# Gated linear attention on one core: the values' projection moved into the bank of queries, keys and gates, and turned by TensorE afterwards

## The chip, the core and the metric

The kernel runs on one core of one Trainium2 chip. The metric is device time in microseconds (us) of one execution; lower is better. Everything is float32, apart from a few bf16 operands in the second phase, which the change doesn't touch.

## The reference, cut to what matters

The whole kernel is a decoder layer over x of 128 rows x 128 tokens x 256 features: gated linear attention, cross attention, and a feed-forward part over selected tokens. The change lies in the first, which computes, for the normalised input h of each row:

```python
q = h @ Wq + bq                      # 256 -> 64
k = sigmoid(h @ Wk + bk)             # 256 -> 64
g = sigmoid(h @ Wg + bg)             # 256 -> 64
v = h @ Wv + bv                      # 256 -> 64
# for each token t:
state = state * g_t[:, :, None] + k_t[:, :, None] * v_t[:, None, :]
out_t = einsum('bkv,bk->bv', state, q_t)
# then
x = x + (out @ Wo + bo)
```

## The kernel before, in words

The first phase (`gla_phase`) treats two rows of x as one unit, so there are 64 units. The recurrence over tokens is unrolled into matrix products: for six distances between tokens, scaled queries and keys are multiplied with each other, and the masked products weigh the values.

Five engines work on several units at once. Each has a `body(i, ...)` whose order is written out by hand, and which steps of different units share: in turn i a step marked `on(2)` works on unit i+2, `on(0)` on unit i, `on(-1)` on unit i-1. `run_skewed` unrolls the first turns and the last, and loops over the rest, two turns to a loop pass. Semaphores between the engines are the only other order; each engine keeps its own queue strictly in order.

In one turn the queues hold, in this order:

- TensorE (PE): `transposes(i+2)` (line 416, four transposes of the normalised input into psT), `levels(i)` (448, 56 small products into psL), `weighted(i-1)` (468, masked products times values, into psO), `project(i+2)` (427, 12 matmuls for queries, keys and gates, feature-major, into psP), `project_out(i-1)` (475, into psW), `values(i+2)` (436, four matmuls, token-major, into psV). The profile counts two instructions for each float32 matmul of 427, 436, 468 and 475.
- ScalarE (ACT): `norm_of(i+2)` (251), `queries_of(i+1)` (268), `place_near(i-1)` (276), `hT_of(i+2)` (282, psT to hT), `outputs_of(i-1)` (287), `gates_of(i+2)` (261, two sigmoids out of psP).
- VectorE (DVE): `stats_of(i+2)` (347), level 0 (340), `mean_of(i+2)` (355), level 1, `mask_of(i-1)` (362), level 2, `v_of(i)` (319, psV plus the bias b_v), level 3, `near_of(i-1)` (369), level 4, `residual_of(i-2)` (373), level 5, `gated_query_of(i+1)` (324).
- GpSimd (POOL): `rstd_of(i+2)` (212 to 217), `blocks_of(i+1)` (230 and 232).
- SyncE (SP): the loads of x, with the constants' loads (`load_consts`) behind the first one.

psP has one semaphore, `proj_ps`, which the last matmul of `project` raises. `gates_of(u)` waits for it. `norm_of(i+3)` stands behind `gates_of(i+2)` in ScalarE's queue, and `transposes(i+3)` waits for `norm_of(i+3)`.

Of the kernel before, what the change touches and what calls it, by code (L numbers as in the profile page):

```python
# [10 lines left out]
ALU = mybir.AluOpType  # L11
ACT = mybir.ActivationFunctionType
AX = mybir.AxisListType

P = 128
D = 256
DC = D // P
KV = 64
# [3 lines left out]
def need(eng, sem, value):  # L22

    if isinstance(value, int) and value <= 0:
        return
    eng.wait_ge(sem, value)
# [58 lines left out]
def gla_phase(nc, units, hbm, x_all, ident, load_after):  # L85
# [5 lines left out]
    with ExitStack() as ctx:  # L91
        sb = lambda name, shape, dt=F32: ctx.enter_context(nc.sbuf_tensor(name, shape, dt))
# [4 lines left out]
        w_qkg = sb("g_w_qkg", [P, 3, DC, KV])  # L97
        w_v = sb("g_w_v", [P, DC, KV])
        w_o = sb("g_w_o", [KV + 1, D])
        b_qkg = sb("g_b_qkg", [P, 3])  # L100
        b_v = sb("g_b_v", [P, 2, KV])
        level_mask = sb("g_level_mask", [P, NEAR_W + P])
        mhalf = sb("g_mhalf", [P, 2])

# [13 lines left out]
        fac = {h: sb(f"g_fac{h}", [P, 2, 2 * (P // h)]) for h in (1, 2, 4, 8, 16, 32)}  # L118
        AL = sb("g_AL", [P, 2, 2, NEAR_W + P])
        near = sb("g_near", [P, 2, 2, 32])  # L120
        v = sb("g_v", [P, 2, 2, KV])
        oT = sb("g_oT", [KV + 1, 2, 2, P])

# [26 lines left out]
        hT_ps = sem("g_hT_ps")  # L150
        hT_done = sem("g_hT_done")
        proj_ps = sem("g_proj_ps")
        v_ps = sem("g_v_ps")
        q_done = sem("g_q_done")
        gates_done = sem("g_gates_done")
# [10 lines left out]
        def load_consts(sp):  # L166
            sp.dma_start(ident[:], hbm["ident"]).then_inc(ident_dma, 16)
            for dst, src in (
                (w_qkg[:, 0], hbm["L0_attn_Wq"]), (w_qkg[:, 1], hbm["L0_attn_Wk"]),
                (w_qkg[:, 2], hbm["L0_attn_Wg"]), (w_v[:], hbm["L0_attn_Wv"]),  # L170
            ):
                sp.dma_start(dst, src.rearrange("(c p) n -> p c n", p=P)).then_inc(w_dma, 16)
            sp.dma_start(w_o[0:KV, :], hbm["L0_attn_Wo"]).then_inc(w_dma, 16)
            sp.dma_start(w_o[KV:KV + 1, :], hbm["L0_attn_bo"].rearrange("(a n) -> a n", a=1)).then_inc(w_dma, 16)
            sp.dma_start(b_qkg[:], hbm["attn_bias_cols"]).then_inc(w_dma, 16)
            for r in range(2):
                sp.dma_start(b_v[:, r, :], hbm["L0_attn_bv"].partition_broadcast(P)).then_inc(w_dma, 16)
            sp.dma_start(level_mask[:], hbm["level_mask"]).then_inc(w_dma, 16)
        NW = 10 * 16

        block = ctx.enter_context(nc.Block())

# [62 lines left out]
        def _(eng):  # L245
# [9 lines left out]
            def gates_of(u, parity):  # L255
                eng.wait_ge(proj_ps, u + 1)
                need(eng, L_ps, u - 1)
                need(eng, blk_done, 6 * (u - 1))
                need(eng, X_done, u - 1)
                for f in (2, 1):  # L260
                    last = eng.activation(X[:, parity, f * P:(f + 1) * P], psP[:, f * P:(f + 1) * P], ACT.Sigmoid, bias=b_qkg[:, f:f + 1])
                last.then_inc(gates_done, 1)

            def queries_of(u, parity):
                eng.wait_ge(proj_ps, u + 1)
                need(eng, L_ps, u - 1)
                need(eng, X_done, u - 1)
                eng.activation(X[:, parity, 3 * P:4 * P], psP[:, 0:P], ACT.Identity, bias=b_qkg[:, 0:1]).then_inc(q_done, 1)

            def place_near(u, parity):  # L270

# [6 lines left out]

            def hT_of(u, parity):
                eng.wait_ge(hT_ps, u + 1)  # L280
                need(eng, v_ps, u - 1)
                eng.activation(hT[:, parity], psT[:].rearrange("p (c b t) -> p c b t", c=DC, b=2), ACT.Copy).then_inc(hT_done, 1)

            def outputs_of(u, parity):
# [4 lines left out]
            def body(i, parity, on):  # L289
                other = 1 - parity  # L290
                if on(2):
                    norm_of(i + 2, parity)
                if on(1):
                    queries_of(i + 1, other)
                if on(-1):
                    place_near(i - 1, other)
                if on(2):
                    hT_of(i + 2, parity)
                if on(-1):
                    outputs_of(i - 1, other)  # L300
                if isinstance(i, int) and i == -2:
                    eng.wait_ge(w_dma, NW)
                if on(2):
                    gates_of(i + 2, parity)
# [3 lines left out]
        def _(eng):  # L308
# [7 lines left out]
            def v_of(u, parity):  # L316
                eng.wait_ge(v_ps, u + 1)
                need(eng, O_ps, u - 1)
                eng.tensor_tensor(v[:, parity], psV[:, 0:P].rearrange("p (b n) -> p b n", b=2), b_v[:], ALU.add).then_inc(v_done, 1)

            def gated_query_of(u, parity):
                eng.wait_ge(gates_done, u + 1)
# [84 lines left out]
        def _(eng):  # L407
# [12 lines left out]
            def project(u, parity):  # L420
                eng.wait_ge(hT_done, u + 1)
                need(eng, gates_done, u)
                need(eng, q_done, u)
                for f in range(3):
                    for ch in range(DC):
                        for r in range(2):
                            last = eng.matmul(psP[r * KV:(r + 1) * KV, f * P:(f + 1) * P], w_qkg[:, f, ch, :],  # L427
                                              hT[:, parity, ch, r, :], start=ch == 0, stop=ch == DC - 1)
                last.then_inc(proj_ps, 1)

            def values(u, parity):
                eng.wait_ge(hT_done, u + 1)
                need(eng, v_done, u)
                for r in range(2):
                    for ch in range(DC):
                        last = eng.matmul(psV[:, r * KV:(r + 1) * KV], hT[:, parity, ch, r, :],
                                          w_v[:, ch, :], start=ch == 0, stop=ch == DC - 1)
                last.then_inc(v_ps, 1)

            def levels(u, parity):  # L440
                eng.wait_ge(X_done, u + 1)
# [36 lines left out]
            def body(i, parity, on):  # L478
                other = 1 - parity
                if on(2):  # L480
                    transposes(i + 2, parity)
                if on(0):
                    levels(i, parity)
                if on(-1):
                    weighted(i - 1, other)
                if isinstance(i, int) and i == -2:
                    eng.wait_ge(w_dma, NW)
                if on(2):
                    project(i + 2, parity)
                if on(-1):  # L490
                    project_out(i - 1, other)
                if on(2):
                    values(i + 2, parity)
            run_skewed(eng, units, LEAD, TAIL, body, DRAIN)


# [1338 lines left out]
def laid_out(inputs):  # L1835

    a = {k: np.asarray(v) for k, v in inputs.items()}
    rows = a["x"].shape[0]
    names = ["x"] + [f"L0_attn_{n}" for n in ("Wq", "Wk", "Wg", "Wv", "Wo", "bv", "bo")]
    names += [f"L0_xattn_{n}" for n in ("Wq", "Wk", "Wv", "Wo", "bo")]  # L1840
    names += [f"L0_ffn_{n}" for n in ("wq", "wk", "wv", "w1", "w2", "router_b")]
    out = {n: a[n] for n in names}
    out["router"] = a["L0_ffn_router_w"].reshape(D)
    out["attn_bias_cols"] = np.stack([np.tile(a[f"L0_attn_b{n}"], 2) for n in "qkg"], 1)
    out["xattn_bias_cols"] = np.stack([a[f"L0_xattn_b{n}"].reshape(DC, P).T for n in "qkv"], 1)
    out["ctx_turned"] = a["ctx_1024"].reshape(rows // 2, 2, P, DC, P).transpose(0, 4, 3, 1, 2)
    out["ln_cols"] = np.stack([a[f"L0_ffn_ln{k}"].reshape(DC, P).T for k in (1, 2)], 1)
# [18 lines left out]
```

## Time and profile before

| what | us |
|---|---|
| median of 3 runs | 1720.35 |
| lowest and highest of the 3 | 1718.24, 1724.18 |
| the profiled execution, its time | 1713.34 |
| the profiled execution, its span | 1711.2 |
| TensorE busy in the span | 1569.7 (92%) |
| VectorE, ScalarE, GpSimd busy | 1348.0, 1223.0, 845.1 |

The span runs from the first to the last instruction of one execution. The first phase takes up roughly the first 399 us of it. Engines are named PE (matmul), PEld (TensorE's weight load, which overlaps PE), DVE, ACT, POOL and SP; L427 is line 427 of the kernel. In a timeline each row is a run of like instructions, with the start of the first and the time to the end of the last; the ends of matmuls are modelled from their size.

### The profile page before, as it was taken

How to read it: one execution, taken by the hardware profiler on the slowest of the kernel's cores; microseconds unless marked ns; L12 is line 12 of the kernel's file. 1: busy time of each engine (PE TensorE's matmuls, PEld its weight loads, DVE VectorE, ACT ScalarE, POOL GpSimd, SP SyncE). 2: the span in 40 equal slices, each digit the busy share in tenths (PEclk: the TensorE clock that was granted, in tenths of full speed). 3: DMA queues.
4: the chain of work that ended last, by engine and by line, in shares of the span. 5: the costliest groups of instructions: out<-in, count | busy, mean ns of one | idle time of the engine just before them, and what ended most of it. 6: DMA issues, size and time to landing. Idle time of an engine off the chain costs nothing. (4 is left out here: it accounts for less than half of the span.)

```text
span 1711.2 us, 73731 instructions
## 1 busy us (share of the span) xinstructions
PE 1569.7 (92%) x27833; PEld 1255.3 (73%) x27833; DVE 1348.0 (79%) x2886; ACT 1223.0 (71%) x2745; POOL 845.1 (49%) x1746
## 2 busy tenths in 40 slices
PE   6999999997999999999999999999999954999997
PEld 5888888884777777777777777777777732888886
DVE  5899999994788888888888888888888873655652
ACT  3666666663888888888888888888888843566663
POOL 4666666661455555555555555555555536111111
PEclk8999999997999999999999999999999977999999
DMA  5540000000001111101111011110111115122121
GB/s 147 161 134 0 0 0 0 0 0 19 21 28 38 37 37 37 33 29 37 37 37 37 25 37 37 37 37 27 35 37 37 40 44 188 34 82 85 61 85 60
DMA packets 70989, 79.46 MB, mean 46 GB/s; under 512 B 7985, under 2 KB 61042, under 8 KB 70898
## 3 DMA queue, kind: packets, MB, share of 16 engines
q1 hardware_dynamic: 69362, 74.05, 13.9%
q0 software_dynamic: 1536, 4.10, 0.7%
q8 instruction: 69, 1.13, 0.3%
q14 instruction: 22, 0.18, 0.0%
HBM read 42.34 MB, written 35.92 MB: 46 GB/s over the span
## 5 line engine op out<-in xcount | busy, mean ns | idle before, releaser
L848 DVE TENSOR_REDUCE a_nmax<-a_psM 128x8 bf16<-128x1024 f32 x256 | 311.8, 1218 | 106.0 <-PE a_psM L987 104.7
L688 POOL TENSOR_TENSOR a_parts<-a_parts 128x512 f32<-128x512 f32 x128 | 162.3, 1268 | 236.5 <-ACT a_parts L788 236.5
L778 ACT ACTIVATE a_pT<-a_psE 128x1024 f32<-128x1024 f32 x256 | 252.2, 1060 | 6.2 <-PE a_psE L1014 6.1
L788 ACT ACTIVATE a_parts<-a_psO,a_half_rows 128x256 f32<-128x256 f32 x512 | 202.3, 494 | 68.4 <-DVE a_oT L864 66.7
L855 DVE RECIPROCAL a_rden<-a_parts 128x256 f32<-128x256 f32 x128 | 223.5, 1746 | 14.1 <-POOL a_parts L688 10.8
L1036 PE MATMUL a_psA<-a_w_o,a_oT 128*128 128x256 f32 x512 | 145.6, 407 | 25.2 <-DVE x_rows L870 23.1
L340 DVE TENSOR_TENSOR g_X<-g_X,g_fac 128x256 f32<-128x256 f32 (+1 forms) x384 | 153.4, 399 | 0.8
L1006 PE MATMUL a_psE<-a_qz,a_kT 32*128 32x256 f32 x2048 | 147.3, 401 | 4.5 <-issue 1.7
L1026 PE MATMUL a_psO<-a_pT,a_v 128*32 128x128 f32 x4096 | 138.3, 276 | 8.4 <-ACT a_pT L778 6.7
L1036 PEld LDWEIGHTS a_psA<-a_w_o,a_oT 128*128 128x128 f32 x512 | 87.7, 191 | 61.9 <-issue 43.4
L972 PE MATMUL a_psE<-a_w_v,a_cT 128*128 128x256 f32 x512 | 130.2, 398 | 2.1 <-ACT a_pT L778 0.5
L1026 PEld LDWEIGHTS a_psO<-a_pT,a_v 128*32 128x32 f32 x4096 | 104.0, 109 | 36.5 <-ACT a_pT L778 30.0
L964 PE MATMUL a_psE<-a_cT,a_w_k 128*128 128x256 f32 x512 | 128.3, 394 | 2.3 <-DVE a_b_o L825 1.2
L954 PE MATMUL a_psA<-a_hT,a_w_q 128*128 128x256 f32 x512 | 127.6, 392 | 1.3 <-ACT a_hT L736 1.3
L730 ACT ACTIVATE a_hn<-x_rows,a_shift,a_rstd 128x256 f32 (+1 forms) x128 | 69.9, 593 | 80.0 <-POOL a_shift L671 80.0
L683 POOL TENSOR_TENSOR x_rows<-x_rows,a_b_o 128x512 f32 (+1 forms) x64 | 81.5, 1273 | 90.4 <-ACT a_hn L730 90.4
L744 ACT ACTIVATE a_qz<-a_psA,a_qb_cols,a_odd_scale 128x256 f32<-128x256 f32 x256 | 124.2, 573 | 2.2 <-PE a_psA L954 2.1
L987 PE MATMUL a_psM<-a_k_bf,a_qz_bf 32*128 32x128 bf16 x2048 | 102.3, 216 | 19.6 <-POOL a_qz_bf L677 14.0
L1006 PEld LDWEIGHTS a_psE<-a_qz,a_kT 32*128 32x128 f32 x2048 | 94.7, 184 | 34.7 <-issue 32.8
L987 PEld LDWEIGHTS a_psM<-a_k_bf,a_qz_bf 32*128 32x128 bf16 x2048 | 61.9, 93 | 78.8 <-issue 57.1
L677 POOL TENSOR_SCALAR a_qz_bf<-a_qz 128x1024 bf16<-128x1024 f32 x64 | 71.7, 1120 | 97.2 <-issue 83.1
L427 PE MATMUL g_psP<-g_hT,g_w_qkg 128*64 128x128 f32 x1536 | 112.8, 284 | 2.9 <-DMA g_level_mask<-in_level_mask 2.0
(206 smaller groups left out, 3665.4 us busy)
## 6 DMA issues: line engine op xcount, KB each, us to landing
x_store<-x_rows SPq DMA_DIRECT2D x64, 260.0 KB, 2.8
x_rows<-in_x SPq DMA_DIRECT2D x64, 256.0 KB, 2.8
a_cT<-in_ctx_turned SPq DMA_DIRECT2D x64, 256.0 KB, 2.6
out_x<-x_rows SPq DMA_DIRECT2D x16, 1024.0 KB, 4.5
f_w<-in_L_ffn_w SPq DMA_DIRECT2D x2, 1024.0 KB, 11.5
f_work<-scratch_idx SPq DMA_DIRECT2D x1, 768.0 KB, 6.9
a_w_q<-in_L_xattn_Wq SPq DMA_DIRECT2D x1, 256.0 KB, 3.3
a_w_k<-in_L_xattn_Wk SPq DMA_DIRECT2D x1, 256.0 KB, 4.1
```

Source lines behind the costliest of these rows:

```text
L340: eng.tensor_tensor(o, a, f, ALU.mult).then_inc(level_done if k < 5 else X_done, 1)
L688: eng.tensor_tensor(parts[:, 0], parts[:, 0], parts[:, 1], ALU.add).then_inc(joined, 1)
L778: eng.activation(pT[:, r, 2 * pair:2 * pair + 2], psE[:, 2 * pair:2 * pair + 2].rearrange("p q (k t) -> p q k t", k=4), ACT.Exp).then_inc( ...
L788: last = eng.activation(parts[:, odd, what], psO[:, odd * 2 * P:(odd + 1) * 2 * P], ACT.Copy, scale=half_rows[:, half:half + 1])
L848: eng.tensor_reduce(out, psM[:].rearrange("p q (k s) -> p q k s", k=4), AX.X, ALU.max, negate=True).then_inc(nmax_done, 1)
L855: eng.reciprocal(rden[:], parts[:, 0, 1]).then_inc(rden_done, 1)
L964: last = eng.matmul(psK[:, m * 2 * P:(m + 1) * 2 * P], w_k[:, ch, m * P:(m + 1) * P], cT[:, parity, ch], start=ch == 0, stop=ch == DC - 1)
L972: last = eng.matmul(psV[:, r * D:(r + 1) * D], cT[:, parity, ch, r, :], w_v[:, ch, :], start=ch == 0, stop=ch == DC - 1)
L987: last = eng.matmul(psM[:, b, k * P:(k + 1) * P], qz_bf[rows, parity, odd, ch, r, :], k_bf[rows, parity, ch, r, :], start=True, stop=True)
L1006: eng.matmul(psE[:, q, ch * 2 * P:(ch + 1) * 2 * P], kT[rows, parity, ch, r, :], qz[rows, parity, :, ch, r, :], start=ch == 0, stop=False, ...
L1026: last = eng.matmul(psO[32 * q:32 * q + 32, (2 * odd + ch) * P:(2 * odd + ch + 1) * P], v1[:, parity, r, 8 * ch + 2 * q + odd, :], pT[:, r ...
L1036: last = eng.matmul(psA[:, r * D:(r + 1) * D], oT[:, r, ch, :], w_o[:, ch, :], start=ch == 0, stop=ch == DC - 1)
```

## The change

The values are projected like queries, keys and gates: feature-major, into the fourth quarter of psP, as a fourth turn of the loop in `project`. ScalarE copies them with the bias into a new tile vT (`values_of`, behind `queries_of`). TensorE turns vT into psV with one transpose (`turn_values(i+1)`, between `levels(i)` and `weighted(i-1)`). VectorE copies psV without adding a bias. `values` disappears from the end of TensorE's turn. The bias comes as a fourth column of the bias tile, so that two broadcast loads fall away.

```diff
-        b_qkg = sb("g_b_qkg", [P, 3])
-        b_v = sb("g_b_v", [P, 2, KV])
+        b_qkgv = sb("g_b_qkgv", [P, 4])
+        vT = sb("g_vT", [P, 2, P])
...
-            sp.dma_start(b_qkg[:], hbm["attn_bias_cols"]).then_inc(w_dma, 16)
-            for r in range(2):
-                sp.dma_start(b_v[:, r, :], hbm["L0_attn_bv"].partition_broadcast(P)).then_inc(w_dma, 16)
+            sp.dma_start(b_qkgv[:], hbm["attn_bias_cols"]).then_inc(w_dma, 16)
             sp.dma_start(level_mask[:], hbm["level_mask"]).then_inc(w_dma, 16)
-        NW = 10 * 16
+        NW = 8 * 16
...
+            def values_of(u, parity):
+                eng.wait_ge(proj_ps, u + 1)
+                need(eng, v_ps, u - 1)
+                eng.activation(vT[:, parity], psP[:, 3 * P:4 * P], ACT.Identity, bias=b_qkgv[:, 3:4]).then_inc(vT_done, 1)
...
             def hT_of(u, parity):
                 eng.wait_ge(hT_ps, u + 1)
-                need(eng, v_ps, u - 1)
+                need(eng, proj_ps, u - 1)
...
                 if on(1):
                     queries_of(i + 1, other)
+                    values_of(i + 1, other)
...
-                eng.tensor_tensor(v[:, parity], psV[:, 0:P].rearrange("p (b n) -> p b n", b=2), b_v[:], ALU.add).then_inc(v_done, 1)
+                eng.tensor_copy(v[:, parity], psV[:, 0:P].rearrange("p (b n) -> p b n", b=2)).then_inc(v_done, 1)
...
                 need(eng, q_done, u)
-                for f in range(3):
+                need(eng, vT_done, u)
+                for f in range(4):
                     for ch in range(DC):
                         for r in range(2):
-                            last = eng.matmul(psP[r * KV:(r + 1) * KV, f * P:(f + 1) * P], w_qkg[:, f, ch, :],
+                            last = eng.matmul(psP[r * KV:(r + 1) * KV, f * P:(f + 1) * P], w_qkg[:, f, ch, :] if f < 3 else w_v[:, ch, :],
                                               hT[:, parity, ch, r, :], start=ch == 0, stop=ch == DC - 1)
                 last.then_inc(proj_ps, 1)
 
-            def values(u, parity):
-                eng.wait_ge(hT_done, u + 1)
+            def turn_values(u, parity):
+                eng.wait_ge(vT_done, u + 1)
                 need(eng, v_done, u)
-                for r in range(2):
-                    for ch in range(DC):
-                        last = eng.matmul(psV[:, r * KV:(r + 1) * KV], hT[:, parity, ch, r, :],
-                                          w_v[:, ch, :], start=ch == 0, stop=ch == DC - 1)
-                last.then_inc(v_ps, 1)
+                eng.transpose(psV[:, 0:P], vT[:, parity], ident[:]).then_inc(v_ps, 1)
...
                 if on(0):
                     levels(i, parity)
+                if on(1):
+                    turn_values(i + 1, other)
                 if on(-1):
                     weighted(i - 1, other)
...
                     project(i + 2, parity)
                 if on(-1):
                     project_out(i - 1, other)
-                if on(2):
-                    values(i + 2, parity)
```

## Rows read from the trace of the kernel before

**Rows 1.** Busy time by engine in three stretches, with granted clock.

```profile
core 0: us, PE busy (x) PEld busy (x) DVE busy (x) ACT busy (x) POOL busy (x), PEclk, DMA share, GB/s
34.00:38.00 4.00, 3.49 (x118) 3.02 (x116) 3.26 (x11) 3.35 (x10) 2.74 (x12) 1.00 0.63 178
60.00:380.00 320.00, 318.34 (x8505) 281.51 (x8501) 298.54 (x837) 209.53 (x616) 213.66 (x840) 1.00 0.11 31
392.00:396.00 4.00, 3.37 (x10) 1.89 (x8) 1.57 (x3) 1.52 (x6) 0.00 (x0) 0.50 0.00 0
```

**Rows 2.** Who waited for whom, 60 to 380 us (total, times, longest).

```profile
ACT g_X L261 <- PE g_psP L427: 56.5, 56, 1.0
```

**Rows 3.** TensorE's timeline over one turn of the loop.

```profile
304.58 1.35 PE L448 MATMUL g_psL<-g_X 64*32 64x32 f32 x108
305.86 0.54 PE L468 MATMUL g_psO<-g_AL,g_v 128*64 128x128 f32 x3
306.30 1.53 PE L427 MATMUL g_psP<-g_hT,g_w_qkg 128*64 128x128 f32 x23
307.75 1.13 PE L475 MATMUL g_psW<-g_w_o,g_oT 65*128 65x256 f32 x4
308.72 1.00 PE L436 MATMUL g_psV<-g_w_v,g_hT 128*128 128x64 f32 x8
309.67 0.66 PE L416 MATMUL g_psT<-ident,g_hn 128*128 128x128 f32 x4
310.26 1.35 PE L448 MATMUL g_psL<-g_X 64*32 64x32 f32 x108
```

**Rows 4.** ScalarE's timeline over the same turn.

```profile
308.02 0.62 ACT L261 ACTIVATE g_X<-g_psP,g_b_qkg 128x128 f32<-128x128 f32 x2 [1.01 <-PE g_psP L427]
308.53 1.08 ACT L251 ACTIVATE g_hn<-x_rows,g_shift,g_rstd 128x256 f32 x2
309.52 0.36 ACT L268 ACTIVATE g_X<-g_psP,g_b_qkg 128x128 f32<-128x128 f32 x1
309.77 1.03 ACT L276 ACTIVATE g_AL<-g_near 32x64 f32<-32x64 f32 x4
310.83 0.60 ACT L282 ACTIVATE g_hT<-g_psT 128x512 f32<-128x512 f32 x1
```

**Rows 5.** TensorE and ScalarE in the turn before, around the transposes.

```profile
301.97 1.13 PE L475 MATMUL g_psW<-g_w_o,g_oT 65*128 65x256 f32 x4
302.78 1.09 ACT L251 ACTIVATE g_hn<-x_rows,g_shift,g_rstd 128x256 f32 x2
304.00 0.65 PE L416 MATMUL g_psT<-ident,g_hn 128*128 128x128 f32 x4
```

**Rows 6.** Groups by line and shape, 60 to 380 us (busy, mean ns).

```profile
L427 PE MATMUL g_psP<-g_hT,g_w_qkg 128*64 128x128 f32 x1344 | 94.4, 275 | 0.0
```

**Rows 7.** VectorE's timeline over the same turn.

```profile
309.05 0.69 DVE L373 TENSOR_TENSOR x_rows<-g_psW,x_rows 128x512 f32 x1 [0.27 <-PE g_psW L475]
309.66 0.36 DVE L340 TENSOR_TENSOR g_X<-g_X,g_fac 128x128 f32<-128x128 f32 x1
```

**Rows 8.** Groups on VectorE: v_of in the first phase, a copy elsewhere.

```profile
L319 DVE TENSOR_TENSOR g_v<-g_psV,g_b_v 128x128 f32<-128x128 f32 x51 | 14.4, 282 | 0.0
L1425 DVE COPY r_wt<-f_psA 128x128 f32<-128x128 f32 x1 | 0.3, 292 | 0.1
```

**Rows 9.** Start of the phase: loads on SP, and the first projections.

```profile
5.27 0.90 SPq L177 DMA_DIRECT2D g_b_v<-in_L_attn_bv  x2
6.21 0.43 SPq L178 DMA_DIRECT2D g_level_mask<-in_level_mask  x1
11.03 2.83 PE L427 MATMUL g_psP<-g_hT,g_w_qkg 128*64 128x128 f32 x24 [1.98 <-DMA g_level_mask<-in_level_mask]
```

**Rows 10.** The gates of units 5 and 63, first and last of 59.

```profile
50.15 0.62 ACT L261 ACTIVATE g_X<-g_psP,g_b_qkg 128x128 f32<-128x128 f32 x2 [0.95 <-PE g_psP L427]
382.44 0.62 ACT L261 ACTIVATE g_X<-g_psP,g_b_qkg 128x128 f32<-128x128 f32 x2 [1.01 <-PE g_psP L427]
```

More of the change, by code:

```diff
@@ L152, in gla_phase @@
         proj_ps = sem("g_proj_ps")
+        vT_done = sem("g_vT_done")
         v_ps = sem("g_v_ps")
@@ L260, in gates_of @@
                 for f in (2, 1):
-                    last = eng.activation(X[:, parity, f * P:(f + 1) * P], psP[:, f * P:(f + 1) * P], ACT.Sigmoid, bias=b_qkg[:, f:f + 1])
+                    last = eng.activation(X[:, parity, f * P:(f + 1) * P], psP[:, f * P:(f + 1) * P], ACT.Sigmoid, bias=b_qkgv[:, f:f + 1])
                 last.then_inc(gates_done, 1)
@@ L267, in queries_of @@
                 need(eng, X_done, u - 1)
-                eng.activation(X[:, parity, 3 * P:4 * P], psP[:, 0:P], ACT.Identity, bias=b_qkg[:, 0:1]).then_inc(q_done, 1)
+                eng.activation(X[:, parity, 3 * P:4 * P], psP[:, 0:P], ACT.Identity, bias=b_qkgv[:, 0:1]).then_inc(q_done, 1)
+            def values_of(u, parity):
+                eng.wait_ge(proj_ps, u + 1)
+                need(eng, v_ps, u - 1)
+                eng.activation(vT[:, parity], psP[:, 3 * P:4 * P], ACT.Identity, bias=b_qkgv[:, 3:4]).then_inc(vT_done, 1)
             def place_near(u, parity):
@@ L1838, in laid_out @@
     rows = a["x"].shape[0]
-    names = ["x"] + [f"L0_attn_{n}" for n in ("Wq", "Wk", "Wg", "Wv", "Wo", "bv", "bo")]
+    names = ["x"] + [f"L0_attn_{n}" for n in ("Wq", "Wk", "Wg", "Wv", "Wo", "bo")]
     names += [f"L0_xattn_{n}" for n in ("Wq", "Wk", "Wv", "Wo", "bo")]
@@ L1843, in laid_out @@
     out["router"] = a["L0_ffn_router_w"].reshape(D)
-    out["attn_bias_cols"] = np.stack([np.tile(a[f"L0_attn_b{n}"], 2) for n in "qkg"], 1)
+    out["attn_bias_cols"] = np.stack([np.tile(a[f"L0_attn_b{n}"], 2) for n in "qkgv"], 1)
     out["xattn_bias_cols"] = np.stack([a[f"L0_xattn_b{n}"].reshape(DC, P).T for n in "qkv"], 1)
```

## The prediction, written before the changed kernel was run

> **What bounds the kernel now.** I read the busy time by stretch first, to see which engine is full in the first phase. TensorE is busy 318.34 of 320 us, at full clock (2.4 GHz), VectorE 298.54, ScalarE 209.53 [rows 1]. Read alone, this says that TensorE is the bound, and that instructions taken from it come back as time. But ends of matmuls are modelled, and a TensorE that waits a tenth of a microsecond between two groups shows no gap. So the next views are the waits and the timelines, where I look for a ring: a chain that leaves TensorE, goes through another engine and comes back to it within one turn.
>
> The waits show one: in each of the 56 turns from 60 to 380 us ScalarE stands idle for 1.0 us until `project` has ended, 56.5 us in all [rows 2]. What stands behind it is `gates_of` and then `norm_of`, and the transposes of the next turn wait for `norm_of`.
>
> Its length is read from the timelines. `project_out` starts at 307.75; the last matmul of `project` ends 0.08 later, at 306.30 + 1.53 = 307.83 [rows 3]. The gates start 0.19 after that, at 308.02, and the normalising ends at 308.53 + 1.08 = 309.61 [rows 4]. The transposes start at 309.67, which is 0.06 later [rows 3]. From the start of `project_out` to the transposes that is 1.92 us. TensorE's own queue needs for the same stretch `project_out` (307.75 to 308.72, 0.97) and `values` (308.72 to 309.67, 0.95), 1.92 as well [rows 3]. In the other turn of the loop pass the stretch takes 304.00 - 301.97 = 2.03, and the normalising ends at 303.87, 0.13 ahead of the transposes [rows 5]. With the 0.06 of the first turn the ring would allow 1.96 here. So the two paths side by side are equally long in one turn and 0.07 apart in the other: `values` lies wholly in the shadow of gates and normalising. A turn takes (382.44 - 50.15) / 58 = 5.729 us [rows 10].
>
> **The change, part by part.**
>
> *Four matmuls more in `project`.* They have the shape of the 12 before them, and come as 8 instructions. 23 such instructions take 1.53 [rows 3], of which the last takes 0.275 [rows 6], so the starts are (1.53 - 0.275) / 22 = 0.057 apart. Eight make 0.46 us. `proj_ps` is raised by the last of all, so the gates, which don't need the values, start 0.46 later, and with them the normalising and the next transposes. All of it lies in the ring.
>
> *`values` removed from the end of the turn.* This frees 0.95 us of TensorE, in the stretch where TensorE will now wait for the normalising. Behind `project_out` (0.97) it stands idle for about 1.92 - 0.97 = 0.95 instead. The gain is what the ring left unused: 0.07 in one turn of two, 0.035 a turn.
>
> *`turn_values`, one transpose between `levels` and `weighted`.* This is in the ring too, since it stands ahead of `project`. No row shows a single transpose between such neighbours. From below: four transposes take 0.66 including the last one's full length, and with a length of 0.27 for one of like shape their starts are (0.66 - 0.275) / 3 = 0.13 apart. From above: a full length, 0.275, and once more the change of group from `levels` to `weighted` (the last small product starts at about 305.93 - 0.25, `weighted` at 305.86 [rows 3], so 0.18), which is 0.45. Where groups follow each other, lengths overlap, so it is nearer to the lower end; I take 0.20. It waits for vT, which ScalarE finishes long before (next part), and for the previous `v_of`, which VectorE finishes ahead of level 5, for which `levels` waited already. Behind a wait here would stand `weighted` and `project`.
>
> The Trainium skill has an own figure for this ("TensorE: Matmul & The Clock Gate", Part 4: PE-mode transpose): about 275 ns for a transpose inside a kernel, by far the most of it latency. The durations here agree with it (0.66 for four that overlap); if the whole 0.275 stood in the ring, the sum below would be 44 instead of 40 us.
>
> *`values_of` on ScalarE.* It is an activation of the shape of `queries_of`, behind which the next one starts 309.77 - 309.52 = 0.25 later [rows 4]. It delays `place_near`, `hT_of` and `outputs_of` by 0.25, but not the normalising, which stands ahead of it in its turn. `place_near` ended at 310.80, 1.13 after the transposes' start, and will end at 1.38; `weighted` needs it at 0.59 + 1.28 = 1.87 [rows 3, 4]. hT ended at 311.43, 1.76 after the transposes' start, and will end at 2.01; `project` needs it at about 1.87 + 0.20 + 0.28 = 2.35. Both are covered, the second with 0.3 to spare. Without that cover it would cost at most its 0.25. ScalarE's busy time rises from 3.7 to 4.0 us of a turn, far from full. vT itself is ready about 0.6 after the transposes' start, over a microsecond ahead of its transpose.
>
> *`v_of` as a copy.* The add takes 282 ns, a copy of this shape out of PSUM 292 [rows 8]: no change, and VectorE isn't what anyone waits for then. Its busy 298.54 of 320 falls to about 84% of a longer turn.
>
> *A second path, through VectorE.* `residual_of` waits for `project_out`, level 5 follows it, and `levels` waits for level 5: residual at 309.05, level 5 done at 310.02, 2.27 after `project_out`'s start [rows 7]. `levels` will start 1.92 + 0.59 = 2.51 after it. Nothing in this path changes, so it stays within the ring, by 0.24 at most. If it did bind, it would add a tenth.
>
> *Two loads fewer.* They took 0.90 us on SP's queue, right ahead of the mask's load, for whose landing the first `project` waited 1.98 [rows 9]. That gives 0.9 us back once, and the loads of x behind them are issued as much earlier.
>
> **The sum.** A turn grows by 0.46 + 0.20 - 0.035 = 0.62 us, from 5.73 to 6.35. From the gates of unit 5 to those of unit 63 there are 58 turns: 36.3 us. The five units before that run partly slower: a first `project` takes 2.83 [rows 9], in which eight more instructions cost 0.94 instead of 0.46. Five turns grow by between 5 x 0.62 = 3.1 and 5 x 1.14 = 5.7, less 0.9 for the loads; I take 3.2. The drain of the phase holds one more transpose, 0.2. In all about 40 us. Against the profiled execution's own 1713.34 (span 1711.2) this gives 1753; that execution lay 7 below the median of the runs, 1720.35, so for the median I forecast 1760. With the ends for the transpose (0.13, 0.45) the turn grows by 0.55 or 0.87, and the whole by 34 or 55 us: 1754 to 1775.
>
> **Rivals.**
>
> *TensorE is the bound after all (faster).* By its queue alone a turn loses 0.95 and gains 0.46 + 0.20, so it shortens by 0.29, 64 times: 19 us, 1702. For it speaks the 99.5% busy [rows 1]. This decides only if gates and normalising reached the transposes less than 0.97 after `project_out`'s start; the rows show 1.92 and 1.90, and no step of that chain gets shorter. The Trainium skill ("Perfetto Trace Analysis", Identifying the Most-Contended Engine) says that matmul busy time is no measure of TensorE's headroom and points to the weight loads' instead; those show 281.51 of 320, 88% [rows 1], which is in line with a TensorE that isn't quite full. Chance 0.05.
>
> *The gain and the growth cancel (within 0.3%).* If the gates did not wait for the new quarter, the ring would grow by only 0.20 - 0.035, about 10 us, and half of that if the transpose slips into the change of group. `proj_ps` on the last matmul speaks against it. Chance 0.02.
>
> *The clock falls (slower still).* TensorE will idle about 0.9 of 6.35 us, 86% busy. The profile has 87% busy at a granted clock of 1.00, and 84% busy at 0.50, which is 1.2 GHz, after stretches of waiting [rows 1]. At half clock a `project` takes 2.83 against about 1.6; the 4.4 us that TensorE has in the ring would grow by about 3. In a quarter of the turns that is 64 / 4 x 3 = 48 us more, 1808. The Trainium skill ("TensorE: Matmul & The Clock Gate", A second HAM failure mode: psum-queue depth-cycling) describes a kernel whose short idles between groups of matmuls made the clock swing between its two levels; here the idle would be of that kind. Against it stands the cited stretch at 1.00. Chance 0.05.
>
> **How the numbers follow.** The likeliest case, slower by about 40 us, gets 0.88, and with the clock's case slower holds 0.93. Faster gets 0.05, same 0.02. What a measurement of this kernel can tell from no change is about 0.3%, 5 us; the runs before spread over 6. The range takes the sum's ends, 1754 to 1775, and the spread of runs at the bottom: 1749 to 1776. It leaves out the two other signs and the clock.
>
> **What would show each step.** In the loop: the gates start every 6.35 us instead of 5.73; 32 instructions of line 427's group for 24; the time from `project_out`'s start to the transposes still 1.9 to 2.0, with TensorE idle about 0.9 ahead of them and that wait put down to the normalising; ScalarE's wait for `project` longer than 1.0; hT done ahead of `project`; the transpose of vT between `levels` and `weighted` taking 0.13 to 0.45; granted clock 1.00. The prediction is wrong if the transposes follow `project_out` at once, or if the turn is shorter than 5.73.

## The result: 2.7% slower, inside the range

| what | before | after |
|---|---|---|
| median, us | 1719.78 (4 runs, 1718.24 to 1724.18) | 1764.97 (4 runs, 1760.56 to 1772.04) |
| ratio after to before | | 1.0271 [1.0239, 1.0302] |
| profiled execution, its time | 1713.34 | 1760.56 |
| its span | 1711.2 | 1758.8 |
| TensorE, VectorE busy | 1569.7, 1348.0 | 1572.5, 1357.8 |
| ScalarE, GpSimd busy | 1223.0, 845.1 | 1238.6, 831.1 |

The forecast was 1760, with a range of 1749 to 1776. TensorE's busy time hardly changed. What grew is its idle time.

Busy time by stretch, of the changed kernel (answers to [rows 1]; the second stretch lies in the last phase and is spoken of at the end of this section):

```profile
60.00:380.00 320.00, 277.38 (x7573) 226.47 (x7571) 273.22 (x744) 198.54 (x598) 177.51 (x748) 1.00 0.11 31
1469.00:1519.00 50.00, 42.67 (x750) 30.22 (x750) 22.82 (x58) 13.37 (x23) 18.30 (x18) 0.63 0.18 52
```

TensorE falls from 318.34 to 277.38 of 320 us, 87%, and its granted clock stays at 1.00 (2.4 GHz). No engine of the changed kernel is full in the loop. That alone says that a chain through several engines sets the turn.

The waits of the changed kernel, 60 to 380 us (answers to [rows 2]; total, times, longest):

```profile
ACT g_X L260 <- PE g_psP L433: 73.1, 50, 2.3
PE g_psT L421 <- ACT g_hn L250: 42.0, 50, 0.9
DVE x_rows L378 <- PE g_psW L477: 34.3, 50, 1.2
```

ScalarE now waits 1.46 us a turn for `project` (1.0 before), and a wait has come up that the profile of before didn't show: TensorE's transposes wait 0.84 us a turn for the normalised input. The two lines name the ring, each from one side.

TensorE's timeline of the changed kernel, one turn (answers to [rows 3]):

```profile
302.04 0.66 PE L421 MATMUL g_psT<-ident,g_hn 128*128 128x128 f32 x4 [0.78 <-ACT g_hn L250]
302.62 1.35 PE L450 MATMUL g_psL<-g_X 64*32 64x32 f32 x108
303.90 0.33 PE L440 MATMUL g_psV<-ident,g_vT 128*128 128x128 f32 x1
304.16 0.54 PE L470 MATMUL g_psO<-g_AL,g_v 128*64 128x128 f32 x3
304.44 0.32 PE L433 MATMUL g_psP<-g_hT,g_w_qkg 128*64 128x128 f32 x1
304.60 1.42 PE L433 MATMUL g_psP<-g_hT,g_w_qkg 128*64 128x128 f32 x22
305.91 0.65 PE L433 MATMUL g_psP<-g_hT,g_w_v 128*64 128x128 f32 x7
306.49 1.13 PE L477 MATMUL g_psW<-g_w_o,g_oT 65*128 65x256 f32 x4
308.52 0.32 PE L421 MATMUL g_psT<-ident,g_hn 128*128 128x128 f32 x1 [0.90 <-ACT g_hn L250]
```

ScalarE's timeline of the changed kernel, the same turn (answers to [rows 4, 5]):

```profile
303.44 0.60 ACT L286 ACTIVATE g_hT<-g_psT 128x512 f32<-128x512 f32 x1
306.75 0.63 ACT L260 ACTIVATE g_X<-g_psP,g_b_qkgv 128x128 f32<-128x128 f32 x2 [1.45 <-PE g_psP L433]
307.29 1.09 ACT L250 ACTIVATE g_hn<-x_rows,g_shift,g_rstd 128x256 f32 x2
```

`project` starts at 304.44, 0.40 after hT is done at 304.04. The gates start 0.26 after `project_out`, the normalising ends at 308.38, and the transposes start at 308.52: 2.03 us after `project_out`'s start, as before. From that start to the next `project_out` is one lap. The turn's parts, each a difference of two starts on TensorE, in the turn shown:

| part of TensorE's turn | before | after |
|---|---|---|
| `project_out` to transposes | 1.92, 2.03 | 1.92, 2.03 |
| transposes to levels | 0.59, 0.58 | 0.58 |
| levels to the next group, `turn_values` or `weighted` | 1.28 | 1.28 |
| `turn_values` to `weighted` | | 0.26 |
| `weighted` to `project_out` | 1.89 | 2.33 |

The gates of units 5 and 63 in the changed kernel (answers to [rows 10]), and of unit 4:

```profile
42.86 0.62 ACT L260 ACTIVATE g_X<-g_psP,g_b_qkgv 128x128 f32<-128x128 f32 x2 [1.39 <-PE g_psP L433]
49.08 0.62 ACT L260 ACTIVATE g_X<-g_psP,g_b_qkgv 128x128 f32<-128x128 f32 x2 [1.39 <-PE g_psP L433]
422.33 0.62 ACT L260 ACTIVATE g_X<-g_psP,g_b_qkgv 128x128 f32<-128x128 f32 x2 [1.45 <-PE g_psP L433]
```

A turn takes (422.33 - 49.08) / 58 = 6.435 us, 0.706 more than 5.729: 41.0 us over 58 turns. About 0.8 us of that is one longer turn at the start of the loop; after it the turns are 6.48 and 6.36 in alternation, 6.42 on average. Unit 5 comes 1.1 us earlier than before. The rest of the phase, from unit 63's gates to the first load of the second phase (437.9 against 399.4), is 1.4 shorter; its granted clock was 0.89, and 0.71 before. Together the first phase costs 38.5 us, of the 47.6 by which the span grew.

The remaining 9 us lie mostly in code that the change doesn't touch. The last phase, from the first copy into r_wt to the last sum into f_xo, took 295.9 us in the profiled execution of before and 304.5 in that of after. Its granted clock was 0.63 from 1469 to 1519 us (row above); before it was 0.93 in the stretch at the same place of the phase, 1430 to 1480. In the profiles of the kernels below this phase took between 296 and 309 us, whatever the first phase was like. Another execution of the changed kernel had 306. The change doesn't go with it: of the kernels below, three with the change have 296 to 299 (values in a bank of their own, with and without the residual late, and values turned at the turn's end), and the longest, 309, is one without it. The granted clock over the whole phase does go with it: 0.90 or more in the profiles up to 299 us, 0.88 or 0.89 in those from 303 us on. What lowers the clock there is not shown.

### The profile page after: what moved, and what is told of

It reads as the page before. It is cut to its first block and busy times, and to the rows that moved or that the text cites. A ratio compares the mean times of both kernels' runs of the same rounds, so it can differ in the third digit from the quotient of the medians.

```text
span 1758.8 us, 74046 instructions
## 1 busy us (share of the span) xinstructions
PE 1572.5 (89%) x27897; PEld 1232.2 (70%) x27897; DVE 1357.8 (77%) x2886; ACT 1238.6 (70%) x2809; POOL 831.1 (47%) x1746
```

## The experiments

Each is timed against the kernel before, whose median was 1721.55, 1721.68 and 1722.39 in the three groups of runs. "Turn" is the distance of the gates, or of `project_out`, from one unit to the next, as a mean over the loop where turns differ. The ratios are estimates from all runs with their 95% interval, and can differ a little from the quotient of the medians.

| kernel | median us | ratio | turn us |
|---|---|---|---|
| the changed kernel again | 1764.9 | 1.0252 [1.0199, 1.0306] | 6.42 |
| values in a bank of their own | 1743.09 | 1.0135 [1.0093, 1.0177] | 6.19 |
| values turned at the turn's end | 1885.68 | 1.0940 [1.0884, 1.0996] | 7.6 to 10.3, mean 8.4 |
| before, with a fourth quarter | 1753.95 | 1.0201 [1.0155, 1.0247] | 6.20 |
| own bank, residual late | 1732.64 | 1.0077 [1.0048, 1.0107] | 5.99 |
| after, norm first | 1756.08 | 1.0205 [1.0172, 1.0238] | 6.27 |
| after, norm first, residual late | 1725.62 | 1.0029 [1.0011, 1.0048] | 5.91 |
| before, norm first, residual late | 1730.88 | 1.0073 [1.0045, 1.0102] | 5.92 |
| turn at the end, `v_of` late | 1745.35 | 1.0138 [1.0104, 1.0172] | 6.16 |
| after, normalising a unit ahead | 1695.64 | 0.9843 [0.9814, 0.9873] | 5.42 |
| before, normalising a unit ahead | 1702.09 | 0.9879 [0.9848, 0.9910] | 5.515 |

**The changed kernel again.** No edit.

> The changed kernel once more, unaltered. Ring theory and its rival (TensorE's own work sets the turn) expect the same: turns of 6.42 us in the first phase and 2.3 to 2.7% over the kernel before. It tells how much of the 8 us that the last phase took longer in the first profile, at half clock, comes back in another execution: if that is chance, the last phase is back at its old length in this profile.

The turns are the same, 6.48 and 6.36 in alternation (gates at 305.78 and 312.15). The last phase was long again, so that this execution did not bring the 8 us back.

**Does the growth come from the fourth quarter ahead of the gates' semaphore?** The values' matmuls go behind it, into a bank and with a semaphore of their own:

```diff
-                for f in range(4):
+                for f in range(3):
...
                 last.then_inc(proj_ps, 1)
+                for ch in range(DC):
+                    for r in range(2):
+                        last = eng.matmul(psF[r * KV:(r + 1) * KV, 0:P], w_v[:, ch, :],
+                                          hT[:, parity, ch, r, :], start=ch == 0, stop=ch == DC - 1)
+                last.then_inc(vproj_ps, 1)
```

> The changed kernel, with the values' quarter projected into a bank of its own behind the other three, under its own semaphore; the gates wait for three quarters only. Same number of instructions on every engine. Ring theory: the quarter leaves the ring and stands in the shadow of gates and normalising, so the turn loses 0.44 of 6.42 and is 5.98 us; 26 us less than the changed kernel in all, about 1.010 of the kernel before. Rival (TensorE's work sets the turn): nothing changes, 6.42 us, 1.027.

The direction is right, but only half of the forecast 0.44 us a turn came (6.42 to 6.19). TensorE's timeline of this kernel:

```profile
305.33 1.13 PE L484 MATMUL g_psW<-g_w_o,g_oT 65*128 65x256 f32 x4
306.81 0.66 PE L423 MATMUL g_psT<-ident,g_hn 128*128 128x128 f32 x4 [0.34 <-ACT g_hn L252]
307.66 1.34 PE L457 MATMUL g_psL<-g_X 64*32 64x32 f32 x108 [0.19 <-DVE g_X L347]
```

And VectorE's:

```profile
306.62 0.69 DVE L380 TENSOR_TENSOR x_rows<-g_psW,x_rows 128x512 f32 x1 [0.92 <-PE g_psW L484]
307.23 0.28 DVE L347 TENSOR_TENSOR g_X<-g_X,g_fac 128x128 f32<-128x128 f32 x1
```

The leg to the transposes shrank from 1.92 and 2.03 to 1.48 and 1.59, that is by 0.44. But `levels` now starts 0.85 and 0.74 after them instead of 0.58, with a wait for VectorE. This is the second path of the prediction: `project_out`, residual, level 5, `levels`, 2.33 us long here. With the first ring shorter, it binds.

**Is it that second path?** The same kernel with `residual_of` behind level 5:

```diff
-                if on(-2):
-                    residual_of(i - 2)
                 if on(0):
                     level_of(i, parity, 5)
                 if on(1):
                     gated_query_of(i + 1, other)
+                if on(-2):
+                    residual_of(i - 2)
```

> The kernel with the values' quarter in a bank of its own, and VectorE's residual sum moved behind level 5 and the gated query, so that level 5 no longer stands behind the wait for project_out. Two rings (through ScalarE's gates and normalising, and through VectorE's residual and level 5): the own bank alone ran at 6.2 us a turn instead of the 5.98 forecast because the second ring held it; with the residual out of the way the turn is the first ring's, 5.73 + 0.26 = 5.99 us, and the whole 1.010 of the kernel before. Rival (the own bank ran at 6.2 for another reason, as contention of ScalarE and TensorE): 6.2 us, no change against it, 1.013.

Two turns took 11.98 us (gates from 306.78 to 318.76), 5.99 each, as forecast. The second path is shown, and the first holds the turn again, longer than in the kernel before by the transpose's 0.26.

**What does removing `values` give?** The kernel before, with the fourth quarter's matmuls added (the gates' weights once more, result unused) and everything else kept:

```diff
-                for f in range(3):
+                for f in range(4):
                     for ch in range(DC):
                         for r in range(2):
-                            last = eng.matmul(psP[r * KV:(r + 1) * KV, f * P:(f + 1) * P], w_qkg[:, f, ch, :],
+                            last = eng.matmul(psP[r * KV:(r + 1) * KV, f * P:(f + 1) * P], w_qkg[:, min(f, 2), ch, :],
```

> The kernel before, with a fourth quarter in project (the gates' matmuls once more, into the unused quarter of the bank) and values kept at the end of the turn. Ring theory: values still fits into the shadow of gates and normalising, so the turn is 5.73 + 0.46 = 6.19 us, 29 us over the kernel before (1.017), the same as the changed kernel with its transpose moved to the end: the removal of values is worth nothing. Rival (TensorE's work sets the turn): 0.95 - 0.26 = 0.69 us more work than the changed kernel, 7.1 us a turn, 1.05.

ScalarE's timeline of this kernel, the gates of three units:

```profile
300.02 0.62 ACT L261 ACTIVATE g_X<-g_psP,g_b_qkg 128x128 f32<-128x128 f32 x2 [1.45 <-PE g_psP L427]
306.13 0.63 ACT L261 ACTIVATE g_X<-g_psP,g_b_qkg 128x128 f32<-128x128 f32 x2 [1.45 <-PE g_psP L427]
312.49 0.62 ACT L261 ACTIVATE g_X<-g_psP,g_b_qkg 128x128 f32<-128x128 f32 x2 [1.45 <-PE g_psP L427]
```

The turns are 6.11, 6.22, 6.11 and 6.36 in a cycle of four, 6.20 on average, where 6.19 was forecast. The changed kernel without its transpose would take 6.42 - 0.26 = 6.16; if dropping `values` were worth its 0.95 there, the kernel that keeps it would need 7.1. The wait of the gates is 1.45, as in the changed kernel. So the quarter alone makes most of the growth, and the 0.95 us that the change takes from TensorE are worth next to nothing there.

**Can the turn of the values leave the ring?** The changed kernel, with `turn_values` moved behind `project_out`:

```diff
-                if on(1):
-                    turn_values(i + 1, other)
...
                 if on(-1):
                     project_out(i - 1, other)
+                if on(1):
+                    turn_values(i + 1, other)
```

> The changed kernel, with the transpose of the values moved from between levels and weighted to the end of the turn, behind project_out. Ring theory: its 0.26 us goes into TensorE's idle time ahead of the transposes of the input, so the turn is 6.16 us; 16 us less than the changed kernel, about 1.017 of the kernel before. Rival (TensorE's work sets the turn): 6.42 us, 1.027.

A miss by far: at full clock a turn takes 7.6 us where 6.16 was forecast, and at the clock that this kernel was granted 8.4 on average. The waits of this kernel, 60 to 380 us:

```profile
DVE g_v L324 <- PE g_psV L440: 118.3, 37, 4.6
PE g_psL L450 <- DVE g_X L345: 52.7, 38, 1.6
```

And one of its stretches (columns as in the busy times by stretch):

```profile
220.00:300.00 80.00, 59.04 (x1499) 50.30 (x1500) 53.27 (x150) 39.81 (x118) 37.86 (x148) 0.91 0.00 0
```

`v_of` stands between levels 2 and 3 in VectorE's queue, and now waits 3.2 us a turn (118.3 / 37) for a transpose that comes at the end of TensorE's turn. Levels 3 to 5 stand behind it, and `levels` waits for level 5. I had priced the moved instruction and not what is queued behind its consumer. And here TensorE, 74% busy, no longer holds its clock: 0.91 in this stretch, 0.70 in the 80 us from 60 to 140. Single turns show the two levels: from 227.79 to 235.36 the clock was 1.00 and the turn 7.57 us, the next, to 244.61, had a mean of 0.82 between 1.00 and 0.50 (2.4 and 1.2 GHz) and took 9.25. So of the 2.3 us a turn that the forecast missed, about 1.4 is the wait and 0.8 the clock. The Trainium skill ("TensorE: Matmul & The Clock Gate", A second HAM failure mode: psum-queue depth-cycling) tells of such a swing from short idles between groups of matmuls. This kernel's clock does swing, with idles of about 0.7 us ahead of the transposes and 1.4 ahead of `levels` in each turn; the changed kernel, 87% busy and with an idle of 0.8 to 0.9 us in each turn, stayed at 1.00.

**The same with the consumer moved too.** `v_of` goes to the end of VectorE's turn as well:

```diff
                     level_of(i, parity, 2)
-                    v_of(i, parity)
                     level_of(i, parity, 3)
...
                 if on(1):
                     gated_query_of(i + 1, other)
+                if on(0):
+                    v_of(i, parity)
```

> The changed kernel with the transpose of the values at the end of TensorE's turn, and VectorE's copy of them (v_of) moved to the end of VectorE's turn. With the transpose alone moved, VectorE waited for it 3 us a turn in v_of, with levels 3 to 5 queued behind; here the copy no longer stands ahead of them. Ring theory: the transpose's 0.26 us goes into TensorE's idle time, 0.58 + 1.28 + 2.33 + 1.97 = 6.17 us a turn, 1.017 of the kernel before. Rival (moving the transpose is costly by itself, or its work must be paid wherever it stands): 6.4 us or more, 1.027 or more.

Turns of 6.11 and 6.22, 6.16 on average, as forecast: 0.26 less than the changed kernel's 6.42. That is the transpose's 0.26 out of the ring.

**Cutting the ring at the normalising.** The changed kernel, with ScalarE's `norm_of(i+3)` ahead of `gates_of(i+2)`, so that the next transposes no longer wait for the gates:

```diff
-                if on(2):
-                    norm_of(i + 2, parity)
...
+                if on(3):
+                    norm_of(i + 3, other)
                 if on(2):
                     gates_of(i + 2, parity)
-            run_skewed(eng, units, LEAD, TAIL, body, DRAIN)
+            run_skewed(eng, units, LEAD + 1, TAIL + 1, body, DRAIN)
```

> The changed kernel with ScalarE's normalising moved ahead of the gates in its queue (it starts one unit earlier), so that the transposes no longer wait for the gates. Two rings: the first is gone, the second, from project_out's start over its end, the residual sum and level 5 to levels (2.30) and back over levels, transpose, weighted and project (1.28 + 0.26 + 2.33), is 6.17 us; 1.017 of the kernel before. Gates ring alone (the theory on record): the turn is what TensorE's own queue needs, 0.58 + 1.28 + 0.26 + 2.33 + 0.97 and a tenth, 5.5 us, 0.993. Rival (the added work on TensorE itself is what costs): 6.42, 1.027.

The waits of this kernel, 60 to 380 us:

```profile
PE g_psL L450 <- DVE g_X L345: 41.9, 50, 0.8
ACT g_hn L250 <- POOL g_shift L216: 15.8, 51, 0.4
```

The transposes come 0.97 after `project_out` now, at once. But `levels` waits for level 5, 0.84 a turn, and the turn is 6.27, 0.1 above the forecast 6.17: the second path again, 2.41 us long here. A theory with the one ring alone said 5.5, and is refuted.

**Both moves together**, norm first and residual late, on the changed kernel and on the one before:

> The changed kernel with both: normalising ahead of the gates, and the residual sum behind level 5 and the gated query. Two rings: both are cut, so TensorE's own queue sets the turn, about 5.5 to 5.6 us, under the 5.73 of the kernel before: 8 to 13 us faster than it, 0.993 to 0.996. Then the change did take work off TensorE, and lost only by what it put into the rings. Rival (the change is costly by its work, whatever the order): above 5.73 us, slower than before.

> The kernel before with the same two moves, without the change. Two rings: they are no longer than TensorE's own queue here, so cutting them gives only the small waits back: 0.58 + 1.28 + 1.89 + 0.97 + 0.95 = 5.67 us a turn or a little less, 0 to 5 us faster than before, 0.997 to 1.000; and 0.1 to 0.2 us a turn slower than the changed kernel with the same moves. Rival (the order alone makes the gain, not the change under it): as fast as the changed kernel with the same moves.

Both missed, 5.9 where 5.5 to 5.67 was forecast, and the kernel before got slower by it. The waits of the first of them, 60 to 380 us:

```profile
POOL g_blk L229 <- ACT g_X L260: 97.8, 54, 1.8
ACT g_hn L250 <- POOL g_shift L216: 78.4, 54, 1.5
POOL g_vare L211 <- DVE g_mv L360: 14.8, 52, 0.4
```

These lines belong to further rings, which start at the gates and come back to them through the scale of the normalising, `rstd_of` on GpSimd. In the turn shown the gates start at 305.67. GpSimd starts the blocks at 306.34 and ends them at 308.85. `rstd_of` stands behind them, but does not start then:

```profile
306.63 0.41 DVE L329 TENSOR_TENSOR g_X<-g_X 128x128 f32<-128x128 f32 x1 [0.41 <-ACT g_X L267]
308.55 0.23 DVE L360 BATCH_NORM_AGGREGATE g_mv<-g_stats 128x2 f32<-128x6 f32 x2
308.19 0.66 POOL L231 TENSOR_SCALAR g_fac<-g_blk 128x8 f32<-128x8 f32 x2
309.00 0.19 POOL L211 TENSOR_SCALAR g_vare<-g_mv 128x2 f32<-128x2 f32 x1 [0.15 <-DVE g_mv L360]
```

It waits 0.15 more for the mean from VectorE, and does so in 52 of the 54 turns. VectorE's gated query waits for `queries_of`, which ScalarE runs behind the gates; the residual sum, now behind the gated query, the statistics, level 0 and the mean follow without a gap. `rstd_of` ends at 310.40, the normalising starts at 310.53, and the next gates behind it at 311.53: 5.86, and 5.91 as a mean over the loop. So two rings lie here close together, 0.15 us apart in this turn, one through GpSimd's blocks and the other through VectorE's gated query and mean. The second ends last, and the residual's new place behind the gated query is a part of it. The second kernel has the same lines (the scale's wait 92.5 us, 54 times) and the same mean turn, with or without the change.

**Taking the normalising a unit ahead on all three engines.** To the two moves: `stats_of`, `mean_of` (VectorE) and `rstd_of` (GpSimd) work on unit i+3:

```diff
-                if on(2):
-                    rstd_of(i + 2, parity)
+                if on(3):
+                    rstd_of(i + 3, 1 - parity)
...
-                if on(2):
-                    stats_of(i + 2, parity, parity)
+                if on(3):
+                    stats_of(i + 3, other, other)
```

> The changed kernel with the whole normalising one unit further ahead: statistics and mean on VectorE, their power on GpSimd, normalising ahead of the gates on ScalarE, and the residual sum behind level 5 and the gated query. With the normalising alone ahead of the gates a turn ran at 5.93, held by a third ring: gates, GpSimd's blocks (2.5), its powers (1.4), normalising (1.1), gates (0.5) and their latencies, about 5.85. Rings theory: with the powers one unit ahead that ring spans two turns, so TensorE's own queue is left, 0.58 + 1.28 + 0.26 + 2.33 + 0.97 and a tenth, 5.5 to 5.6 us, under the 5.73 of the kernel before: 0.991 to 0.995 of it. Rival (the change costs by its work): 5.73 us or more.

> The kernel before with the same moves and without the change. Rings theory: TensorE's queue sets the turn, 0.58 + 1.28 + 1.89 + 0.97 + 0.95 = 5.67 us or a little less, 0.997 to 1.000 of the kernel before, and 0.1 us a turn slower than the changed kernel with the same moves. Rival (the order alone makes any gain): as fast as the changed kernel with the same moves.

Busy time of the first of them (with the change), 60 to 360 us:

```profile
60.00:360.00 300.00, 299.75 (x8523) 258.15 (x8522) 296.97 (x822) 225.17 (x666) 197.63 (x823) 1.00 0.11 33
```

And of the second (the kernel before with the same moves):

```profile
60.00:360.00 300.00, 300.00 (x8331) 270.09 (x8331) 297.41 (x814) 201.65 (x596) 197.72 (x815) 1.00 0.12 34
```

TensorE's timeline of the first:

```profile
305.32 1.34 PE L450 MATMUL g_psL<-g_X 64*32 64x32 f32 x108
306.59 0.33 PE L440 MATMUL g_psV<-ident,g_vT 128*128 128x128 f32 x1
306.85 0.54 PE L470 MATMUL g_psO<-g_AL,g_v 128*64 128x128 f32 x3
309.18 1.13 PE L477 MATMUL g_psW<-g_w_o,g_oT 65*128 65x256 f32 x4
310.14 0.60 PE L421 MATMUL g_psT<-ident,g_hn 128*128 128x128 f32 x4
310.73 1.34 PE L450 MATMUL g_psL<-g_X 64*32 64x32 f32 x108
```

TensorE's timeline of the second:

```profile
305.84 1.13 PE L475 MATMUL g_psW<-g_w_o,g_oT 65*128 65x256 f32 x4
306.81 1.00 PE L436 MATMUL g_psV<-g_w_v,g_hT 128*128 128x64 f32 x8
307.65 0.61 PE L416 MATMUL g_psT<-ident,g_hn 128*128 128x128 f32 x4
308.18 1.35 PE L448 MATMUL g_psL<-g_X 64*32 64x32 f32 x108
309.46 0.54 PE L468 MATMUL g_psO<-g_AL,g_v 128*64 128x128 f32 x3
311.36 0.92 PE L475 MATMUL g_psW<-g_w_o,g_oT 65*128 65x256 f32 x3
```

Both kernels beat the kernel before, by 1.6% and 1.2%. Both turns are shorter than forecast: 5.42 where 5.5 to 5.6 was said, and 5.515 where 5.67 was. With the rings cut, the change makes the turn shorter, by 0.1 us: `values` gone gives 0.85 (`project_out` to transposes 0.96 against 1.81), `project` takes back 0.43 (2.33 against 1.90), the transpose 0.25 (1.53 against 1.28) and transposes to levels 0.06. The rival, that the order alone makes the gain, holds for the larger part: 0.21 of the 0.31 us a turn. The two medians lie 6.5 us apart, about 64 turns of 0.1, but their runs overlap (1687.42 to 1697.76, 1692.16 to 1709.14); the change's own gain rests on the turns of one profile each.

What bounds them now? TensorE and VectorE both show 99% and more. The Trainium skill ("Perfetto Trace Analysis", Identifying the Most-Contended Engine) takes occupancy as a fair measure for VectorE and not for TensorE, whose weight loads (258.15 of 300, 86%) say more; by that VectorE, 296.97 of 300, would be the bound of the faster kernel. The trace agrees. Level 5 is the last of these two:

```profile
309.82 0.76 DVE L345 TENSOR_TENSOR g_X<-g_X,g_fac 128x256 f32<-128x256 f32 x2
```

It ends at 310.58, and `levels` starts 0.15 later, at 310.73. That distance is the same in every turn, and the same as in the kernels above in which TensorE stands waiting for level 5. In the second kernel level 5 ends 0.94 ahead of `levels`, and there TensorE's own queue sets the turn. So the last few hundredths of the gain went to VectorE's queue. No run took work from VectorE to say how much.

## Why the prediction was right, and which terms were off

**The bound.** That a ring and not TensorE's busy time sets the turn was right: the changed kernel is slower with more idle on TensorE, and the fourth quarter alone, with `values` kept, gives 0.47 of the growth of 0.69 a turn, of which the transpose is 0.26. But the kernel before was read too kindly in one point. I took ring and queue for equally long between `project_out` and the transposes, 1.92 each [rows 3]. With the ring cut, `values` and `project_out` take 1.81 in the same queue, and transposes to levels 0.53 instead of 0.59: the turn is 5.515, not 5.729. A row that follows another at once isn't proof that nothing was waited for. The release was the better sign: in the kernel before, the transposes start 0.06 and 0.13 after the normalising's end [rows 3, 4, 5], just as in the changed kernel, where TensorE visibly waits. The ring held the kernel before by 0.21 us in every turn.

**The quarter in `project`.** Forecast 0.46, measured 2.33 - 1.89 = 0.44. The spacing of starts read from [rows 3] was the right price. The prediction's half-clock price, 2.83 for the first `project` [rows 9], lies where the profile shows no lower clock (1.00 from 11 to 14 us); a `project` at a granted 0.50 took 2.89 for 23 instructions, from 41.54 in the kernel before, so the size stands.

**The single transpose.** Forecast 0.20, measured 0.26 in the changed kernel, 0.25 in the kernel with the rings cut and 0.26 when it left the ring: nearer to a full length (0.275) than I chose, inside the bounds of 0.13 and 0.45. The mean of its own record is 328 ns, so that only 0.07 of it overlaps with the next group. The Trainium skill's figure of about 275 ns ("TensorE: Matmul & The Clock Gate", Part 4: PE-mode transpose), stated there beside a bf16 measurement, came closer than my estimate.

**The slack of 0.035.** It didn't come. The leg was 1.92 and 2.03 in the two turns of a pass, as before. I reckoned that the release of the transposes would take 0.06 in both turns, but in the one it takes 0.14 (normalising done at 308.38, transposes at 308.52) even when TensorE stands waiting for it. The 0.13 of [rows 5] was delay of the release and no sign of a full queue.

**The sum.** The turn grew by 0.706 instead of 0.62, 41.0 us over 58 turns instead of 36.3. In the steady loop it is 0.69: quarter 0.44 and transpose 0.26. The start was forecast at +3.2 and came out at -1.1. The loads did what was said and a little more: the first `project` comes 1.2 us earlier, as these rows of TensorE's timeline of the changed kernel show (answers to [rows 9]):

```profile
9.82 2.83 PE L433 MATMUL g_psP<-g_hT,g_w_qkg 128*64 128x128 f32 x24 [0.78 <-ACT g_hT L286]
12.40 0.89 PE L433 MATMUL g_psP<-g_hT,g_w_v 128*64 128x128 f32 x6
```

The rest is a stall of TensorE at the entry of the loop in the profiled execution of before. There the gates of unit 4 came 10.3 us after those of unit 3 (34.21 to 44.48), with an idle in the midst of `levels` that no semaphore explains and a `project` at a granted clock of 0.50 behind it:

```profile
40.55 0.52 PE L448 MATMUL g_psL<-g_X 64*32 64x32 f32 x9 [3.06 <-issue]
```

In the profiled execution of after this distance was 6.2 (36.63 to 42.86); in another execution of the same kernel it was 11.7 (36.18 to 47.88). It belongs to the execution, not to the kernel. The drain was forecast at +0.2 and came out at -1.4. The lower clock of before in this stretch (0.71 against 0.89) goes with it, but no run isolates it. So 39.7 forecast against 38.5 measured for the phase is in part luck: two errors of opposite sign, the turns too small by 5 us, the start too large by 4. The medians lie 45 apart, not 38.5. The other execution of after, which had the stall as before had, reached the second phase at 446.2, 46.8 later than before; between the two lies the difference of the medians.

**The covered steps.** hT is done 0.40 ahead of `project` (forecast 0.3). The copy with ScalarE in front (285 ns, 282 before) changed nothing. The path through VectorE stayed inside the ring, as said, and the experiments show how near it was: with 0.44 taken from the first ring, the turn shrank by only 0.23 before this path held it.

**The rivals.** TensorE as the bound (1702) is refuted for this order of the queues. With the rings cut the change does shorten the turn, but by 0.10 and not by the 0.29 of that rival, because `values` is worth 0.85 there, the transpose costs 0.25 and VectorE's queue is nearly as long. That 5.73 - 0.29 = 5.44 lies close to the 5.42 measured is chance: 0.21 of the difference comes from the order. Cancelling is refuted by the gates' wait of 1.45. The clock stayed at 1.00 in the loop, so that rival did not happen in the changed kernel; with the values turned at the turn's end it did.

## What to carry to other kernels

When an engine is nearly full and another waits for it once in each turn, follow that wait round until it comes back: work taken from the full engine in the shadow of such a ring is worth next to nothing, and work put into the ring ahead of its semaphore costs all of its time. Before moving a step, list what stands behind its consumer in each queue it touches; here every ring that was cut showed the next, first through VectorE's queue and then through GpSimd's and VectorE's at once, and a step moved late became part of a new one; only moving the whole chain of the normalising a unit ahead paid. Make the order loose first, then judge a change to the work: the same change costs 2.7% in the one order and gains about 0.1 us a turn in the other.

## What the runs showed of the hardware

- In the same kernel the release from ScalarE's last normalising to TensorE's transposes takes 0.06 us in one turn of a loop pass and 0.14 in the other, TensorE waiting in both.
- A single float32 transpose of 128 x 128 between two other groups costs 0.25 to 0.27 us of TensorE's queue, where four in a row start 0.13 apart on average.
- TensorE at 87% busy with an idle of 0.8 to 0.9 us in each turn of 6.4 kept a granted clock of 1.00; at 74% busy, with idles of 0.7 and 1.4 us in each turn, it was granted 0.91, in turns of 7.6 us at 1.00 and of 9.2 at 0.82.
- An untouched phase varied between 296 and 309 us from one profiled execution to another, with a granted clock of 0.90 to 0.94 over the phases up to 299 us and of 0.88 or 0.89 over those from 303 us on.
- TensorE starts 0.15 us after the end of the VectorE instruction that it waits for, in every turn of the four kernels in which level 5 releases `levels` (own bank, values turned at the turn's end, after with norm first, after with the normalising a unit ahead).
